# Gates in two halves, the output projection folded into the value projection, and the second normalisation moved to ScalarE

## The diff under test

The gates are computed for tiles 0 to 15 and tiles 16 to 31 apart. The first half's scaling is placed between the third and the fourth round of h, the second half's is spread over the first turns of the decay loop. The idle products between the rounds of h are gone. W_write and the gated W_out are multiplied once, and the value projection uses the product, so the scan gives the projected output directly, in two PSUM banks in turn; the transposed output, its copy and the projection per chunk are gone. The second normalisation's two wide operations per chunk go from VectorE to ScalarE, which needs an offset (minus mean times rstd) that VectorE makes.

```diff
@@ scalar
+            def gate_exps(h):
+                hs = half_tiles(h)
+                act.wait_ge(s_gz, h + 1)
+                act.activation(tok[:, 9:11, hs], tok[:, 9:11, hs], ACT.Exp, scale=-1.0)
+                link(act.activation(g_t0[:, hs], g_t0[:, hs], ACT.Exp, scale=-1.0))
+                act.activation(g_t0[:, hs], g_t0[:, hs], ACT.Ln, bias=one_t[:]).then_inc(s_ge, 1)
...
             for i in range(4):
+                if i == 3:
+                    act.wait_ge(s_w, 16 * N_SMALL)
+                    act.activation(neg_a[:], alog[:], ACT.Exp).then_inc(s_nega, 1)
+                    gate_exps(0)
                 squares(i)
                 if i >= 2:
                     rkT_copy(i - 1)
...
+            decay_exps(0)
+            dec_t_copy(0)
+            gate_exps(1)
 
             for n in range(NCH):
...
                 ins.then_inc(s_l, 1)
+                if n == 2:
+                    decay_exps(1)
+                if n == 4:
+                    dec_t_copy(1)
...
-            def oT_copy(n):
-                act.wait_ge(s_oTp, n + 1)
-                if n >= 1:
-                    act.wait_ge(s_y, n)
-                act.activation(oT[:], bank[1][:, 0:2 * P].rearrange("p (b w) -> p b w", b=B),
-                               ACT.Copy).then_inc(s_oT, 1)
...
+            def ln2_norm(n):
+                act.wait_ge(s_nm2, n + 1)
+                if n >= 2:
+                    act.wait_ge(s_h2, n - 1)
+                for b in range(B):
+                    ins = act.activation(xn2[:, n % 2, b, :], x_all[:, 2 * n + b, :], ACT.Identity,
+                                         bias=nm2[:, n % 2, b:b + 1], scale=rs2[:, n % 2, b:b + 1])
+                ins.then_inc(s_xn2, 1)
...
             for n in range(JOIN_AHEAD, NCH + 5):
+                if 2 <= n < NCH + 2:
+                    ln2_norm(n - 2)
@@ vector
             h_of(1)
-            ln1_stats(3)
-            h_of(2)
-            h_of(3)
             dve.wait_ge(s_mod, 2)
...
+            after(rows_there)
+            dve.memset(dec3[:], 0.0).then_inc(s_hi, 1)
...
+            ln1_stats(3)
+            h_of(2)
+            dve.wait_ge(s_nega, 1)
+            dve.tensor_scalar(neg_a[:], neg_a[:], -1.0, None, ALU.mult).then_inc(s_nega, 1)
+            dve.wait_ge(s_nega, 2)
+            gate_logits(0)
+            h_of(3)
+            decays(0)
             dve.wait_ge(s_ga, 1)
-            after(rows_there)
             link(bounded(5))
             dve.tensor_tensor(gb_diff[:], mods[:, 5, 1, :], mods[:, 5, 0, :], ALU.subtract)
             dve.wait_ge(s_w, 16 * N_SMALL)
             dve.wait_ge(s_const, N_CONST)
+            sums(0)
+            split(0)
...
+            gate_logits(1)
+            token_scalars(0)
+            dve.wait_ge(s_vop, 1)
+            dve.tensor_copy(w_vo[:], bank[3][:, 0:B * D].rearrange("p (b d) -> p b d", b=B)).then_inc(s_vo, 1)
 
             for n in range(NCH):
                 q = n % 2
...
                 ins.then_inc(s_m, 1)
+                if n == 0:
+                    decays(1)
+                if n == 1:
+                    sums(1)
+                if n == 2:
+                    split(1)
+                if n == 3:
+                    token_scalars(1)
...
             def ln2_norm(n):
                 dve.wait_ge(s_rs2, n + 1)
                 if n >= 2:
-                    dve.wait_ge(s_h2, n - 1)
-                for b in range(B):
-                    ins = dve.tensor_scalar(xn2[:, n % 2, b, :], x_all[:, 2 * n + b, :], mv2[:, n % 2, b, 0:1],
-                                            rs2[:, n % 2, b:b + 1], ALU.subtract, ALU.mult)
-                ins.then_inc(s_xn2, 1)
+                    dve.wait_ge(s_xn2, n - 1)
+                dve.scalar_tensor_tensor(nm2[:, n % 2, :], mv2[:, n % 2, :, 0], -1.0, rs2[:, n % 2, :], ALU.mult,
+                                         ALU.mult).then_inc(s_nm2, 1)
@@ tensor
-            pe.wait_ge(s_const, N_CONST)
-            for i in range(2):
-                pe.wait_ge(s_var1, i + 1)
-                idle_products(6, 2)
             for g in range(0, NG, 2):
-                pe.wait_ge(s_h, g + 1)
-                idle_products(5, IDLE_FRONT)
-                pe.wait_ge(s_h, g + 2)
-                idle_products(3, IDLE_FRONT)
+                if g == 6:
+                    pe.wait_ge(s_hi, 1)
+                    pe.wait_ge(s_const, N_CONST)
+                    decay_sum_products(0)
                 rk_transposes(g)
                 rk_transposes(g + 1)
...
+            decay_rows_of(0)
             pe.wait_ge(s_mods, 1)
...
+            pe.wait_ge(s_rkT, NG)
+            pe.matmul(bank[3][:, 0:B * D], w_write_sb[:], w_out_ga[:].rearrange("p b d -> p (b d)"), start=True,
+                      stop=True).then_inc(s_vop, 1)
             pe.wait_ge(s_dt, 1)
+            pe.wait_ge(s_gz, 2)
+            pe.wait_ge(s_vo, 1)
 
             for n in range(NCH):
                 q = n % 2
+                if n == 2:
+                    decay_sum_products(1)
+                if n == 4:
+                    decay_rows_of(1)
+                if n == NCH // 2:
+                    pe.wait_ge(s_dt, 2)
...
-                    ins = pe.matmul(v_bank(n)[:, b * P:(b + 1) * P], rkT(n, b), w_write_sb[:], start=True, stop=True)
+                    ins = pe.matmul(v_bank(n)[:, b * P:(b + 1) * P], rkT(n, b), w_vo[:, b, :], start=True, stop=True)
...
             def y_of(n):
-                pe.wait_ge(s_oT, n + 1)
-                if n >= 1:
-                    pe.wait_ge(s_xa, n)
                 if n == 0:
                     pe.wait_ge(s_vbl, len(LATE_VB))
-                for b in range(B):
-                    ins = pe.matmul(bank[2][:, b * P:(b + 1) * P], oT[:, b, :], w_out_ga[:, b, :], start=True, stop=True)
+                if n >= 2:
+                    pe.wait_ge(s_xa, n - 1)
+                for b in range(B):
+                    t = 2 * n + b
+                    dst = bank[1 + n % 2][:, b * P:(b + 1) * P]
+                    pe.matmul(dst, reT_all[:, t, :], S[:, n % 2, b, :], start=True, stop=False)
+                    ins = pe.matmul(dst, attnT_all[:, t, :], vn[:, n % 2, b, :], start=False, stop=True)
                 ins.then_inc(s_y, 1)
```

More of the change, by code:

```diff
@@ L35, with build @@
 FAR = 1.0e30
-def build(nc, x, c_t, wmod, w_write_t, w_gates_t, w_out_t, dt_bias, a_log,
+def build(nc, x, c_t, wmod, w_write, w_gates_t, w_out_t, dt_bias, a_log,
           cent_t, ln_g_t, ln_b_t, w1_t, b1_t, w2_t, b2, out):
@@ L167, in build @@
         w_out_ga = sb("w_out_ga", [P, B, D])
+        w_vo = sb("w_vo", [P, B, D])
         cent_sb = sb("cent_sb", [P, E])
@@ L192, in build @@
         dec_res = sb("dec_res", [P, 2, NT])
-        dec_t = sb("dec_t", [3 * Q, P], BF16)
+        dec_t = [sb(f"dec_t{h}", [3 * Q, P], BF16) for h in range(2)]
         st2 = sb("st2", [P, B, 6])
@@ L196, in build @@
         rs2 = sb("rs2", [P, 2, B])
+        nm2 = sb("nm2", [P, 2, B])
         ln2 = sb("ln2", [P, 2, B])
@@ L242, in build @@
         s_nega = sem("exp_a_log_done")
+        s_vop = sem("write_out_product_in_psum")
+        s_vo = sem("write_out_product_done")
+        s_hi = sem("upper_mods_read_and_split_cleared")
         s_var1 = sem("ln1_stats")
@@ L296, in build @@
         s_rs2 = sem("ln2_rstd")
+        s_nm2 = sem("ln2_offsets")
         s_xn2 = sem("ln2_normalised")
@@ L340, in v_bank, with half_tiles, logit_bank, decay_sums @@
             return bank[4 if n == NCH - 1 else 2 + n % 2]
+        def half_tiles(h):
+            return slice(h * (NT // 2), (h + 1) * (NT // 2))
+        def logit_bank(h):
+            return bank[2 + 4 * h]
+        def decay_sums(h, which):
+            return bank[5 - 2 * h][:, which * NT:which * NT + NT // 2]
+        def dec_rows(h):
+            return bank[7 - 5 * h][0:3 * Q, 0:P]
         def rkT_bank(g):
@@ L412, in _ @@
                     sp.dma_start(mod_in, wmod).then_inc(s_wmod, 16)
-            for dst, src in ((w_write_sb[:], w_write_t), (w_gates_sb[:], w_gates_t), (w_out_sb[:], w_out_t),
+            for dst, src in ((w_write_sb[:], w_write), (w_gates_sb[:], w_gates_t), (w_out_sb[:], w_out_t),
                              (cent_sb[:], cent_t), (ln_g_sb[:], ln_g_t), (ln_b_sb[:], ln_b_t),
@@ L435, in _ @@
                                  ids[:, 2 * n:2 * n + 2].unsqueeze(2)).then_inc(s_ids[n % RING], 16)
-            sp.wait_ge(s_oTp, NCH)
+            sp.wait_ge(s_y, NCH)
             sp.dma_start(b2_bc, b2.partition_broadcast(P)).then_inc(s_b2, 16)
@@ L532, in _ @@
             for n in range(NCH):
+                pool.wait_ge(s_tok, 1 + n // (NCH // 2))
                 ts = slice(2 * n, 2 * n + 2)
@@ L662, in _, with decay_exps, dec_t_copy @@
             rstd1(1)
+            def gate_exps(h):
[4 more added lines that the diff above has]
+                act.activation(g_t0[:, hs], g_t0[:, hs], ACT.Ln, bias=one_t[:]).then_inc(s_ge, 1)
+            def decay_exps(h):
+                hs = half_tiles(h)
```

(113 more changed lines are left out.)

56 lines of the change are left out of this document (removed).

## The computation

```python
# x: (2, 2048, 128); chunks of 64 steps, all in float32
mod = silu(c) @ wmod                      # sa, ca, ga, sb, cb, gb; ga and gb bounded away from 0
h = layernorm(x) * (1 + ca) + sa
# gated delta rule on h
v = h @ W_write.T
gate, beta = sigmoid(h @ W_gate.T), sigmoid(h @ W_beta.T)
decay = -exp(A_log) * softplus(h @ W_alpha.T + dt_bias)
rk = h / norm(h);  wk = rk shifted by one step
dec = cumsum(decay) in each chunk
M = strict_lower((wk * beta) @ wk.T * exp(dec_i - dec_j));  A = inverse(I + M)
v, wkcd = A @ (v * beta), A @ (wk * beta * exp(dec))
# scan over the chunks, state S (128x128)
v_new = v - wkcd @ S
o = (rk * exp(dec)) @ S + lower(rk @ wk.T * exp(dec_i - dec_j)) @ v_new
S = S * exp(dec_last) + (wk * exp(dec_last - dec)).T @ v_new
x = x + ga * (h + (o * gate) @ W_out.T)
h = layernorm(x) * (1 + cb) + sb
# expert of the largest h @ centroids.T; layernorm, 128 -> 512 -> 128 with relu, weighted by sigmoid
x = x + gb * ffn(h)
```

## The kernel as it stood

| | |
|---|---|
| measured, median of 3 | 327.45 us |
| profiled execution | 327.68 us, span 325.5 us |
| TensorE busy | 257.5 us, 79% |
| VectorE busy | 248.1 us, 76% |
| ScalarE busy | 209.4 us, 64% |
| GpSimd busy | 156.1 us, 48% |
| mean granted clock of TensorE | 0.89 |

### Profiler output for the unedited kernel

The page is one execution under the profiler, slowest core; times in us unless marked ns, Lnnn a source line. Parts: engine busy times, 40 slices in busy tenths (PEclk is TensorE's granted clock), DMA queues, the critical chain, the costliest instruction groups (busy, mean ns, idle before and its releaser), DMA issues.

```text
span 325.5 us, 8062 instructions
## 1 busy us (share of the span) xinstructions
PE 257.5 (79%) x2167; PEld 216.4 (66%) x2168; DVE 248.1 (76%) x979; ACT 209.4 (64%) x729; POOL 156.1 (48%) x234
## 2 busy tenths in 40 slices
PE   0868297599666768999999988476899999999960
PEld 0325276477555557899989888341499999989950
DVE  3899997468899962379999999966178777777860
ACT  2086674399799942558897686563477777677720
POOL 6065562487486010033476766787034444444450
PEclk9965659599999967999999999857899999999995
DMA  7720000000000250000012722143323233333200
GB/s 199 193 83 1 0 2 0 0 3 1 0 0 4 62 198 2 2 0 3 19 52 70 275 81 69 41 141 111 85 76 99 83 95 90 99 85 90 81 30 0
DMA packets 20211, 20.57 MB, mean 63 GB/s; under 512 B 7616, under 2 KB 18116, under 8 KB 19920
## 3 DMA queue, kind: packets, MB, share of 16 engines
q1 hardware_dynamic: 17392, 13.78, 15.3%
q0 software_dynamic: 2784, 6.37, 5.5%
HBM read 12.56 MB, written 8.01 MB: 63 GB/s over the span
## 4 chain that ended last, share of the span: by engine, by line
PE 43%; DVE 27%; ACT 14%; issue 7%; DMA 3%; POOL 1%; SPq 1%; ACTq 1%; DVEq 0%
PE bank L1648 11%; PE bank L1658 10%; DVE h_all L886 5%; PE bank L1430 2%; ACT kd_all L710 2%; ACT wkbe_all L708 2%; ACT vb_all L717 2%; DMA x_all<-x 2%; PE bank L1526 2%; PE bank L1365 2%; PE bank L1533 2%; DVE ring L1085 2%; DVE h_all L894 1%; DVE h_all L891 1%; DVE st L871 1%
## 5 line engine op out<-in xcount | busy, mean ns | idle before, releaser
L606 POOL DMA_INDIRECT out<-h_all,vb_all x39 | 38.2, 978 | 52.7 <-DVE h_all L1304 51.2
L1658 PE MATMUL bank<-m_all,h_all 128*128 x312 | 42.3, 278 | 2.6 <-ACT h_all L837 1.2
L1648 PE MATMUL bank<-vb_all,rk_all 128*128 128x128 f32 x312 | 43.3, 282 | 0.0
L1283 DVE TENSOR_SCALAR h_all<-bank,b_sb 128x128 f32<-128x128 f32 x78 | 23.9, 347 | 24.5 <-PE bank L1648 18.0
L1658 PEld LDWEIGHTS bank<-m_all,h_all 128*128 128x128 f32 x312 | 37.9, 191 | 4.7 <-issue 4.6
L1648 PEld LDWEIGHTS bank<-vb_all,rk_all 128*128 128x128 f32 x312 | 37.8, 191 | 0.1
L589 POOL DMA_INDIRECT bucket<-work,slot_i x32 | 32.0, 1001 | 8.0 <-issue 7.7
L1365 PE MATMUL bank<-ones_bf,ident_bf 128*128 128x512 bf16 x93 | 32.0, 493 | 4.6 <-DVE h_all L894 2.3
L580 POOL TENSOR_TENSOR ring<-ring,mods 128x256 f32<-128x256 f32 x16 | 11.6, 726 | 43.7 <-DVE ring L1085 43.7
L830 ACT ACTIVATE vb_all<-bank,ln_b_sb,ln_g_sb 128x128 f32<-128x128 f32 x39 | 17.9, 459 | 20.5 <-PE bank L1640 18.1
L826 ACT ACTIVATE rk_all<-rkT_all 128x512 f32 x39 | 24.5, 633 | 6.7 <-issue 6.3
(11 more groups left out here) (253 smaller groups left out, 821.2 us busy)
## 6 DMA issues: line engine op xcount, KB each, us to landing
vb_all<-bucket SPq DMA_DIRECT2D x39, 130.0 KB, 2.1
x_all<-x SPq DMA_DIRECT2D x8, 256.0 KB, 5.4
rkT_all<-w_t SPq DMA_DIRECT2D x1, 2048.0 KB, 7.6
m_all<-w_t SPq DMA_DIRECT2D x1, 2048.0 KB, 8.5
bucket<-blank SPq DMA_DIRECT2D x1, 1040.0 KB, 5.7
out<-h_all,vb_all POOLq DMA_INDIRECT x39, 2.3
bucket<-work,slot_i POOLq DMA_INDIRECT x32, 2.8
h_all<-b SPq DMA_DIRECT2D x1, 512.0 KB, 4.3
```

Of the source, the lines that this page charges most:

```text
L606: pool.indirect_dma_start(out=out_rows, out_offset=bass.IndirectOffsetOnAxis(ap=tile_rows[u][:, COL_ID:COL_ID + 1].bitcast(U32), axis=0), ...
L1283: ins = dve.tensor_scalar(hidT[u % 2][:, c * P:(c + 1) * P], bank[2 + u % 2][:, c * P:(c + 1) * P], b1_sb[:, c:][:, bass.ds(e // P, 1)], 0 ...
L1648: ins = pe.matmul(bank[2 + 2 * half + u % 2][:, at * P:(at + 1) * P], w1_tile[:, u % 4, c * P:(c + 1) * P], zT[u % 2], start=True, stop=True)
L1658: ins = pe.matmul(bank[6 + u % 2][:, 0:D], hidT[u % 2][:, c * P:(c + 1) * P], w2_rows[:, c * D:][:, bass.ds(e, D)], start=(c == 0), stop=( ...
```

## Timing with the edit

The edit cost 3.4% of the run time.

The changed kernel takes 338.19 us (median of four runs, 337.73 to 338.72), against 327.06 us for the kernel before in the same session (326.55 to 327.74). The ratio is 1.034, with a 95% interval of 1.031 to 1.037: slower by 11.1 us, outside the range of 320.5 to 328.8 us.

A forecast was written before the change was run, and what follows sets the result against it. The prediction took each stage to be bound by the engine with the longest program, VectorE in the scan. It summed 327.45 + 1.5 (before and in the loop) - 4 (scan) = 324.9 us, range 320.5 to 328.8 us.

The forecast's parts named there:

- VectorE idles for some 6 us, and GpSimd's catching up gives back up to 4 us: Before the decay loop: VectorE, free at about 38.3 us, waits for ScalarE's exponential until about 44.5 us; GpSimd catches up meanwhile.
- The loop starts near 62.5 us: Decay loop's start, 62.11 us before the change: expected near 62.5 us, no earlier, despite about 4.9 us leaving the gate chain.
- 4.9 us less for the gate chain: Serial gate chain before the decay loop: only the second half's logit scaling, about 0.8 us, stays; about 4.9 us leave.
- Plus 1 to 2 us in the loop: Decay loop: VectorE takes the second half's small operations on top of 15.2 us busy in 21.5 us, with some stalls.
- the forecast 3.5 us: Decay loop: the second half's small operations were to add about 3.5 us of work on VectorE.
- ScalarE's slack shrinks to little, and a gain of 0.25 us a chunk is left: Scan of 16 chunks: VectorE saves about 0.45 us a chunk, ScalarE gains about 0.5; counted 0.25 a chunk, 4 us in all.
- TensorE loses two projection products a chunk: Scan: with the projection folded, TensorE has two products fewer per chunk; no time of its own was given.
- My sentence for the other side: Slower case, chance 0.20: unrecovered VectorE wait and loop stalls add 6 us, ScalarE's queue halves the scan's gain; about 331.5 us.

## Afterwards

### Why the prediction was wrong

The forecast was 324.9 us; the kernel takes 338.19 us, against 327.06 us before (ratio 1.034, 1.031 to 1.037).

**The main cause** is that two of the three parts lengthen stages, and the third gives nothing. The changed kernel was 11.1 us over the kernel before of its session; the variants below are given by the same distance. Computing the gates in halves is the dearest: with the gates whole, the idle products (matmuls between the rounds of h whose results nothing reads) in place, and the other two parts kept, the kernel took 330.97 us, 3.1 us over. In the profiled executions 4.7 us of the difference lie before and in the decay loop, and the rest in where TensorE's clock stood. The halves alone were not run, and this variant brought the idle products back as well; but the changed kernel with idle products back was 11.2 us over, so their absence alone does not explain it. The end of the decay loop says the same: it came at 83.6 to 83.9 us in the three kernels with whole gates and at 88.6 to 92.4 us in the five with halves. The second normalisation on ScalarE is next: put back on VectorE in the changed kernel it gave 333.3 us, 5.4 us over; moved alone in the kernel before it gave 331.12 us, 3.3 us over. The folded projection (the product of W_write and W_out in place of W_write) beside the moved normalisation changed nothing: 330.97 us with it, 331.12 us without.

- **VectorE idles for some 6 us, and GpSimd's catching up gives back up to 4 us: held.** VectorE had nothing to do from 36.3 to 42.6 us, and the eight normalisations then took 2.14 us instead of 6.14 us. With the first half's scaling behind the last round, so without the wait, they took 6.15 us; the loop started only 0.8 us earlier, as ScalarE's last squares then waited for the first half's logits, which they follow in its program.

- **The loop starts near 62.5 us: missed, it started at 64.33 us.** With the give-back in full, as it came, the terms written down (4.9 us less for the gate chain, 6 us of waiting, 4 us given back) come to 59.2 us. The forecast of 62.5 us allowed for some 3 us more without a term, and the measured start is 5.1 us above the terms. The term that was missing is the first half's own small operations, which I had let move for free. They stand on VectorE behind the last round of h, where GpSimd is at its two wide operations a group. The timelines of VectorE and GpSimd in the changed kernel:

```profile
48.05 1.27 DVE L981 TENSOR_TENSOR tok<-tok 128x16 f32<-128x16 f32 x1
49.35 1.31 DVE L982 TENSOR_SCALAR tok<-tok,neg_a 128x16 f32<-128x16 f32 x1
...
51.82 0.28 DVE L932 TENSOR_SCALAR work<-mods 128x256 f32<-128x256 f32 x1
...
55.50 0.17 DVE L993 TENSOR_TENSOR tok<-tok 128x16 f32<-128x16 f32 x1
```

```profile
47.61 1.67 POOL L539 TENSOR_TENSOR wkbe_all<-h_all,mods 128x512 f32<-128x512 f32 x1 [6.29 <-DVE h_all L926]
49.36 1.26 POOL L541 TENSOR_TENSOR x_all<-x_all,wkbe_all 128x512 f32<-128x512 f32 x1
```

And VectorE in the kernel before, behind its last round:

```profile
46.90 1.34 DVE L900 TENSOR_SCALAR work<-mods 128x256 f32<-128x256 f32 x1
```

  An addition of 16 columns took 1.27 us and ended as GpSimd's operation ended; the next took 1.31 us beside the next one of GpSimd; one of the same size took 0.17 us at 55.50 us, with GpSimd idle. The five small operations of the decays held VectorE for 3.8 us. Then came a wait of 0.5 us for the decay sums, which stand on TensorE behind gate products of 3.57 us, and the split of the decays (1.5 us). But the collision with GpSimd was there before: the operations on the modulation (mods) that stood in this place were held up (1.34 us for 256 columns at 46.90 us), and behind the decays the same one took 0.28 us. They gave back about 2 us, and the moved mod copies 1.3 us.

  By these rows the delay adds up: the last round ends 2.5 us later (48.1 against 45.6 us), from there to the last copy of transposed rows is 2.4 us longer (10.13 against 7.78 us), and from that copy to the loop 2.7 us shorter (6.1 against 8.7 us). The last figure is what is left of the gain that was forecast as 4.9 us: less the weights' product and its copy (0.97 and 0.44 us in the chain) and less slower gate products (3.58 us at the clock's lower level, against 2.17 us before) it comes to 2.1 us.

- **Plus 1 to 2 us in the loop: too small, it was 2.6 us.** The loop went from 21.7 to 24.3 us; with the gates whole it took 22.1 us. VectorE's added work was smaller than the forecast 3.5 us: 17.6 us busy in the loop against 15.0 us. What the forecast left out is that each chunk passes TensorE, ScalarE and VectorE with only two buffers, so an operation on one engine between two chunks holds up the other two: TensorE waited 1.9 us for the split alone.

- **ScalarE's slack shrinks to little, and a gain of 0.25 us a chunk is left: wrong in sign, and this is the failed step of the scan.** The normalisations cost 0.88 us a chunk on ScalarE (486 ns each; on VectorE 344 ns), first in its turn and ahead of the copies of u and wT (the two products with the inverse that the next chunk needs). Before, then after, with the shortest, median and longest in ns:

```profile
L1085 DVE TENSOR_SCALAR ring<-x_all,mv,rs x32: 338/344/348, 137.7 to 212.6; 128x128 f32<-128x128 f32 x32
```

```profile
L797 ACT ACTIVATE ring<-x_all,nm,rs x32: 477/486/496, 146.3 to 223.4; 128x128 f32<-128x128 f32 x32
```

  By the waits they also closed a ring: copies, product of wT and S, v_new, offset, normalisation. VectorE's wait for the product went from 8.3 to 16.7 us, and the scan from its second to its last such product from 68.8 to 72.1 us: 0.24 us a turn longer, where 0.25 us a chunk shorter was forecast. With the normalisation back on VectorE that part took 68.8 us again. With it behind the third normalisation in ScalarE's turn the wait for the offset was gone and the turns stayed at 5.22 us, so how much is the ring and how much the 0.88 us of work stays open. I had compared busy shares (25 of 35 us) and not followed what stands ahead of the copy that the next chunk needs.

- **"TensorE loses two projection products a chunk": true, and worth nothing.** With folded projection and the normalisation on VectorE, each of the 14 turns of the scan behind the first agreed with the kernel before within 0.03 us, though TensorE had 5.4 us less work; VectorE had the same 61.2 us.

- **Not forecast at all: the clock.** The joins and the scan's first turn took 3.1 us more at a clock of 0.53 to 0.65. Their code is the same in all variants but for the projection, and took 17.3 to 22.0 us. Three variants with the gates in halves (idle products back; the first half's scaling behind the last round; the normalisation later in ScalarE's turn) had the upper level in the first turn (4.23 us), and the kernel with whole gates and only the normalisation moved had 7.01 us at 0.52, so the low clock there is not tied to the halves. What moves it was not settled; by an estimate from these lengths some 2 to 3 of the 11 us hang on it.

My sentence for the other side named the right ingredients, stalls in the loop and ScalarE's queue, but still counted a gain in the scan and gave 331.5 us. The Trainium skill, in "SBUF — State Buffer", section "Who interferes with whom", says that a VectorE instruction with two SBUF inputs contends with a GpSimd instruction that reads SBUF, that one in a two-port mode contends with GpSimd, and that the one that comes later waits for the whole instruction. The trace agrees: a 16-column addition with two SBUF inputs ended with GpSimd's operation, at 49.3 us. Read with that in mind, the row of 6.14 us against 2.14 us would have warned that small operations moved beside GpSimd are not small.

### What to carry to other kernels

Before wide work goes to a less busy engine, write down that engine's in-order turn and look at what stands behind the new work: if it is a copy on which the next turn of a recurrence depends, the new work can lengthen the turn even where the busy share leaves room (here 0.88 us of it cost 0.24 us a turn). When a serial chain of tiny operations is split to overlap it, price the tiny operations by what runs beside them in the new place, ask what stood in that place before and was held up there, and count every engine that a two-buffer pipeline holds up. Try such parts one at a time: here two of them lengthened stages and the third gained nothing beside them, which the sum of the three does not show.

### What was unexpected of the hardware

- A VectorE addition of 128 x 16 took 1.27 us beside a GpSimd operation of 128 x 512, and one of the same size 0.17 us with GpSimd idle.
- TensorE's granted clock fell in the middle of the scan: with the gates whole it was 1.00 from 170.0 to 173.4 us, where TensorE was busy 2.10 of 3.40 us, and 0.50 from 173.4 to 176.8 us, where it was busy throughout. The executions that had the upper level in the scan's first turn (4.23 us) had one turn of 5.8 to 6.75 us later in the scan; those with a slow or half-slow first turn (5.86 to 7.01 us) did not.
- Forty-four more idle products ahead of the loop left the eight tiles' gate products that mattered at 3.58 us, the duration that they had without them.
